# Audio tower: solve in two halves, attention by quadrants, temporal filter in 128-row products, first norm centred by its weights

**Profiler page.** One profiled execution on the slowest core, in us unless ns is written; L12 is line 12 of the kernel. 1 busy time (PEld: TensorE's weight loads), 2 busy tenths in 40 slices (PEclk: granted clock), 3 DMA queues, 4 the chain that ended last, 5 costly groups with the idle time before them and its releaser, 6 DMA issues.

```text
span 1299.2 us, 30380 instructions
## 1 busy us (share of the span) xinstructions
PE 1088.5 (84%) x13760; PEld 672.8 (52%) x13760; DVE 890.8 (69%) x1301; ACT 533.8 (41%) x840; POOL 193.6 (15%) x106
## 2 busy tenths in 40 slices
PE   3879867989999869899789999798888798777786
PEld 2534642557645447455457445475355574543454
DVE  6222579656899666898666898667997578963253
ACT  0236332534346543357443356343375413212252
POOL 2021303051030140020420110510300400000000
PEclk9989986989999999999999999999989898888999
DMA  6000000000000000000000000000000000000000
GB/s 245 9 9 1 2 10 9 3 1 3 10 9 2 3 16 3 9 9 2 2 17 3 9 1 3 17 3 2 1 1 3 16 3 2 1 3 16 0 1 16
DMA packets 5684, 15.20 MB, mean 12 GB/s; under 512 B 464, under 2 KB 3344, under 8 KB 5172
## 3 DMA queue, kind: packets, MB, share of 16 engines
q1 hardware_dynamic: 2496, 10.32, 2.1%
q10 hardware_dynamic: 3060, 2.95, 0.7%
HBM read 10.31 MB, written 2.95 MB: 10 GB/s over the span
## 4 chain that ended last, share of the span: by engine, by line
PE 61%; DVE 19%; ACT 10%; issue 5%; DMA 2%; POOL 1%; ACTq 1%; SPq 0%; DVEq 0%; POOLq 0%
PE fz L669 6%; PE pp L476 6%; DVE PdE L1479 4%; PE fz L550 4%; PE pp L471 4%; PE ff L485 4%; PE ff L476 4%; PE fz L684 3%; PE ff L471 3%; PE pp L466 3%; DVE U L1483 3%; PE fz L738 3%; PE fz L680 3%; PE ff L481 3%; PE pp L930 2%
## 5 line engine op out<-in xcount | busy, mean ns | idle before, releaser
L1479 DVE TENSOR_TENSOR PdE<-U,wkv 128x64 f32<-128x64 f32 (+28 forms) x174 | 132.5, 762 | 3.0
L1483 DVE TENSOR_REDUCE U<-PdE 128x32 f32<-128x64 f32 (+28 forms) x174 | 119.7, 688 | 6.0
L1732 POOL TENSOR_TENSOR arena<-arena,XN 128x960 f32<-128x960 f32 x24 | 58.7, 2464 | 391.3 <-DVE arena L1359 391.3
L969 ACT ACT_TABLE_LOAD x57 | 73.1, 1283 | 57.4 <-PE ff L481 24.3
L466 PE MATMUL pp<-prm 128*128 128x240 f32 x350 | 86.3, 399 | 10.1 <-DVE xcsq L1653 6.4
L476 PE MATMUL pp<-xn,prm 128*128 128x480 f32 x192 | 90.1, 618 | 4.6 <-DVE xn L1306 4.5
L466 PEld LDWEIGHTS pp<-prm 128*128 128x128 f32 x350 | 70.6, 207 | 29.6 <-issue 9.5
L1209 ACT ACTIVATE kx<-xcsq,prm 128x256 f32<-128x256 f32 (+1 forms) x192 | 76.3, 481 | 0.0
L1779 POOL TENSOR_TENSOR S<-S,PL 128x1024 f32<-128x1024 f32 x6 | 12.3, 2054 | 426.4 <-DVE S L1506 426.4
L550 PE MATMUL fz<-Xs,diag 32*32 32x240 f32 x1280 | 72.4, 371 | 0.0
L684 PE MATMUL fz<-arena,wkv 30*32 30x120 f32 x1536 | 68.5, 260 | 0.5 <-DVE arena L1443 0.5
(11 more groups left out here) (248 smaller groups left out, 2220.8 us busy)
## 6 DMA issues: line engine op xcount, KB each, us to landing
x<-x_in SPq DMA_DIRECT2D x12, 256.0 KB, 2.6
out<-kx ACTq DMA_DIRECT2D x18, 128.0 KB
prm<-params_in SPq DMA_DIRECT2D x1, 2156.0 KB, 7.7
wkv<-dft_in SPq DMA_DIRECT2D x1, 1792.0 KB, 17.0
prm<-params_in SPq DMA_DIRECT2D x1, 1636.5 KB, 11.3
wkv<-params_in SPq DMA_DIRECT2D x1, 1001.0 KB, 13.2
out<-kx ACTq DMA_DIRECT2D x6, 96.0 KB
prm<-params_in SPq DMA_DIRECT2D x1, 271.0 KB, 3.5
```

The lines of the kernel that those rows point to most:

```text
L1479: tt_(prod.rearrange("p (e i) n -> p e i n", e=2), Ue[:, :, :, 0:t + 1], M1p[:, :, t, 0:t + 1].unsqueeze(2).broadcast_to([P, 2, HS, t + 1] ...
L1483: v.tensor_reduce(U[:, :, t], prod, AX, ALU.add).then_inc(s("u"), 1)
```

**Old kernel.**

| | before |
|---|---|
| median of 3 executions | 1306.93 us |
| profiled execution: its time / span of the trace | 1300.99 us / 1299.2 us |
| PE busy | 1088.5 us (84%), 13760 matmul instructions |
| DVE busy | 890.8 us (69%), 1301 instructions |
| ACT busy | 533.8 us (41%), 840 instructions |
| POOL busy | 193.6 us (15%) |
| mean granted clock of PE | 0.945 of full speed |

**Reference program.**

```python
h = conv1d(conv1d(x, gauss9, pad=4), w_temporal, stride=4)        # depthwise, 32 taps, 64 channels
h = layernorm(h @ w_proj.T + b_proj) * gamma + beta
# recurrent attention, 16 heads of 16, for every t:
#   s = s * w_t + (s @ a_t)[:, None] * b_t + v_t[:, None] * k_t ;  y_t = s @ q_t
h = h + rwkv(layernorm(h))
h = h + lora_mixture(layernorm(h))                                 # router, top 2 of 6
# self attention over the 16 sequences at each time step, 16 heads of 16:
scores = einsum('bhtd,bhsd->bhts', q, k);  o = softmax(scores) @ v
gate = softmax((relu(x @ W1.T + b1) @ W2.T + b2) @ head_signatures.T)
h = h + (o * gate) @ Wo.T + bo
h = h + real(ifft(fft(layernorm(h)) @ w)) + bias
```

**Modification.** The solve is cut at row 15: rows 1 to 14 as before, then the solved rows are transposed, 128 calls of a 32x32-quadrant matmul (`mid`) carry them into rows 15 to 29, four VectorE operations add them, and rows 16 to 29 take only columns from 15 on. The attention puts four heads' quadrants on the partitions: scores, values, gate logits and the weighted sum become 32-row or 32-column matmuls by quadrant and block, the keys get two masked copies instead of eight, and each tile's weights are turned by one 128-partition transpose. The temporal filter runs on TensorE in all chunks as 128x64 products that take two taps each. The mean over features is subtracted from `w_proj` and `b_proj` once, and the first norm's mean and subtraction are gone. The order list and the fills are new.

```diff
 FILL (calls, all chunks):
-    ln1_mean 6, ln1_var 5, lo 12, wa 9, k1 3, ss 1, GB0 45, rk 5, gn_mean 18, Wo 6, router 1, base1 2, ln3_var 16,
-    W1 7, sc1 36, sc2 51, sc3 19, av2 2, av3 10, ln4_var 7                                        (261)
+    centre 4, ln1_mean 2, ln1_var 1, lo2_0 3, rk 51, G 1, gn_mean 5, gn_var 4, Wo 11, base1 7, W1 4, sc2 3,
+    av0 3, sc3 1, ln4_var 1                                                                       (101)
```

```diff
 # TensorE, temporal filter
-                    for k in range(part * KT // TAP_GROUPS, (part + 1) * KT // TAP_GROUPS):
-                        for q in range(QUADS):
-                            r = slice(32 * q, 32 * q + 32)
-                            last = mm(fz[r, 3, 0:8 * TC], diag[r, k, :], Xs[r, :, k % STRIDE, k // STRIDE:k // STRIDE + TC],
+                    for f in range(2):
+                        for g in range(2):
+                            last = mm(acc[64 * g:64 * g + 64, :, :], diag[:, part, f, :],
+                                      Xs[:, f, 8 * g:8 * g + 8, part:part + TC],
 # TensorE, first norm
-                yield "ln0_mean"
-                stats(ff[:, 0, 0:N], Hf[c % 2], s("f_mean"), s("proj_sb"), c * 2)
 # TensorE, solve
+                yield "mid0"
+                for a in range(2):
+                    for q, b in units():
+                        r, k = slice(32 * q, 32 * q + 32), slice(32 * q, 32 * q + HALF)
+                        last = mm(mid[r, a, b, :, :], U_tok[k, a * B + b, :], M1r[k, :, HALF:, a * B + b],
+                                  start=True, stop=True, skip_group_check=True)
 # TensorE, attention
-                for i, (t0, n) in enumerate(TILES):
-                    last = mm(pp[0:n, 0, 16 * i:16 * i + 16], tsg[:, t0:t0 + n], w("sig", 64), start=True, stop=True)
+                for b in range(BLOCKS):
+                    for q in range(QUADS):
+                        last = mm(pp[32 * q:32 * q + 32, 0, 16 * b:16 * b + 16], tsg[:, 32 * b:32 * b + 32],
+                                  sig2[:, :, 2 * q:2 * q + 8], start=True, stop=True, skip_group_check=True)
-                    for i in tiles:
-                        for k in range(2):
-                            last = mm(vq(i, n), xn[:, k, t0:t0 + n], w2("Wv1", k), start=(k == 0), stop=(k == 1))
+                    for j, b in enumerate(blocks):
+                        for k in range(2):
+                            for q in range(QUADS):
+                                last = mm(pp[32 * q:32 * q + 32, bank, 64 * j:64 * j + 64], xn[:, k, 32 * b:32 * b + 32], ...)
-                    for qd in range(n // 32):
-                        for h in range(2):
-                            last = mm(bank[32 * qd:32 * qd + 32, h * 256:(h + 1) * 256],
-                                      q1[:, h, t0 + 32 * qd:t0 + 32 * qd + 32], kx[:, h, :, 32 * qd:32 * qd + 32], ...)
+                    for b in range(nb):
+                        for h in range(2):
+                            for q in range(QUADS):
+                                last = mm(pp[r, 1, at:at + 64], q1[r, h, cols], kx[r, h, :, cols], ...)
-                    for h in range(16):
-                        last = mm(pp[r:r + 32, 0, at:at + n], Vx[0:n, i, hp, hh, :], PT[0:n, h, 0:n], ...)
+                    for b in range(nb):
+                        for h in range(2):
+                            for e in range(2):
+                                for q in range(QUADS):
+                                    last = mm(pp[r, 0, at:at + 32], Vx[r, 4 * i + b, h, e, :],
+                                              P2[i % 2][r, 4 * b + 2 * h + e, :], ...)
 # ScalarE, attention
-                    for e in range(8):
-                        last = a(kx[:, :, e, 0:n], k1[:, :, t0:t0 + n], ACT.Identity, scale=col("head_mask", e))
+                    for e in range(2):
+                        last = a(kx[:, h, e, :], PB[:, h, :], ACT.Identity, bias=bkm[:, e, h:h + 1], scale=meo[:, e:e + 1])
 # VectorE, filter of chunk 0 and first norm
-                for k in range(KT):
-                        stt(out=to, in0=src, scalar=col("w_temporal", k), in1=to, op0=ALU.mult, op1=ALU.add)
-                yield "ln0_xc"
-                centred(XNh, c * F_NORMS + 1, "f_", H, by_t(bh(ff[:, 0, 0:N])))
 # VectorE, solve
-                for t in range(1, TC):
+                rows = [t for t in range(1, TC) if t != HALF]
+                for n, t in enumerate(rows):
+                    if t == HALF + 1:
+                        v.transpose(U_tok[:, :, :].rearrange("p u e -> p e u"), U[:, :, :]).then_inc(s("u_tok"), 1)
+                        for a in range(2):
+                            W2 = W[:, a * B:(a + 1) * B, HALF:]
+                            for e in range(2):
+                                stt(out=W2, in0=mid[:, a, :, e, :], scalar=meo[:, e:e + 1], in1=W2, op0=ALU.mult,
+                                    op1=ALU.add).then_inc(s("w2"), 1)
+                        v.transpose(U[:, :, HALF:TC].rearrange("p e t -> p t e"), W[:, :, HALF:]...)
+                    first = 0 if t < HALF else HALF
+                    k = t + 1 - first
-                    tt_(prod.rearrange("p (e i) n -> p e i n", e=2), Ue[:, :, :, 0:t + 1],
-                        M1p[:, :, t, 0:t + 1].unsqueeze(2).broadcast_to([P, 2, HS, t + 1]), ALU.mult)
+                    tt_(prod.rearrange("p (e i) n -> p e i n", e=2), Ue[:, :, :, first:t + 1],
+                        M1p[:, :, t, first:t + 1].unsqueeze(2).broadcast_to([P, 2, HS, k]), ALU.mult)
                     v.tensor_reduce(U[:, :, t], prod, AX, ALU.add).then_inc(s("u"), 1)
 # VectorE, attention: turn of the weights
-                    for qd in range(n // 32):
-                        r = slice(32 * qd, 32 * qd + 32)
-                        last = v.transpose(PT[r, :, r], P1[r, i % 2, :, :])
+                    v.transpose(P2[i % 2][:, 0:g], P1[i % 2][:, 0:g]).then_inc(s("P2"), 1)
 # VectorE, once: centring of the projection
+                v.tensor_reduce(cen[:, 0:1], wp, AX, ALU.add)
+                ts(cen[:, 0:1], cen[:, 0:1], 1.0 / D, None, ALU.mult)
+                ts(wp, wp, cen[:, 0:1], None, ALU.subtract)
```

More of the change, by code:

```diff
@@ L30 @@
 TAP_GROUPS = 8
+PHASES = 2
+HALF = 15
 F32 = mybir.dt.float32
@@ L65 @@
 STAGES = {
[L66 to L69, removed]
+    "setup": "diag centre fold fold_base folds fold_m fold_sb",
+    "conv": "smooth0 shift smooth_sb0 smooth1 smooth_sb1 " + " ".join(f"taps{k}" for k in range(TAP_GROUPS)) + " conv_sb",
+    "light": """proj proj_sb ln0_sq ln0_var ln0_std ln0_out ln0_affine ln1_mean ln1_xc ln1_sq ln1_var
         ln1_std ln1_out""",
@@ L76 @@
         aco1 ace1 ut""",
-    "late": " ".join(f"s{t}" for t in range(1, TC)) + " utok UQ0 yq0 st0 UQ1 yq1 st1 sn snew",
+    "late": " ".join(f"s{t}" for t in range(1, HALF)) + " utok1 mid0 w2_0 mid1 w2_1 ut2 "
+            + " ".join(f"s{t}" for t in range(HALF + 1, TC)) + " utok UQ0 yq0 st0 UQ1 yq1 st1 sn snew",
     "light_back": """G G_sb gn_mean gn_xc gn_sq gn_var gn_std gn_out bonus gated Wo h1
@@ L95 @@
[L95 to L99, removed]
@@ L105 @@
[L105 to L109, removed]
@@ new lines @@
+    ln1_sq ln1_out fold_m ln1_std @1 shift smooth_sb0 @0 xx @1 smooth0 @0 mix lo lo2_0 lo_sb @1 smooth_sb1 @0
+    tmp0 lo2_1 tmp1 lo2_2 xm1 tmp2 lo2_3 xm0 tmp3 @1 smooth1 @0 xm2 wa fold_sb k1 xm3 wa_sb @1 taps0 @0 k1_sb z
+    mask z_sb @1 taps1 @0 z_abs kp z_log @1 taps2 taps3 @0 k_sb kkr0 km0 @1 taps4 @0 mk_sb0 lsig @1 taps5 @0
+    kk_sq0 kkr1 km1 ld @1 taps6 taps7 @0 r mk_sb1 kk_sq1 wm @1 conv_sb @0 r_sb cum ss ek rn kkn g1 norm vp Pd k2
+    g1_sb v_sb am0 am_sb0 am1 GB0 am_sb1 mix0 aqe kmix bw sq sa sk rkp vt rkv pl gbm0 rk gbe0 GB1 kt rkb bt gbm1
@@ new lines @@
+    taps0 @0 s18 @1 k1_sb z @0 s19 @1 z_sb @2 taps1 @1 z_abs @0 s20 @1 kp z_log @0 s21 s22 s23 @2 taps2 @0 s24
+    @2 taps3 @1 k_sb @0 s25 @1 km0 @0 s26 @2 taps4 @1 mk_sb0 kkr0 @2 taps5 @1 lsig kk_sq0 km1 @0 s27 @1 ld @2
+    taps6 taps7 @1 kkr1 r @0 s28 @1 mk_sb1 @0 s29 @1 kk_sq1 wm r_sb cum ss @2 conv_sb @1 ek rn @0 utok @1 g1
+    norm @0 UQ0 yq0 @1 Pd g1_sb vp @0 st0 @1 v_sb kkn am0 am_sb0 @0 G_sb @1 am1 @0 UQ1 @1 am_sb1 mix0 kmix @0
+    gn_mean yq1 st1 sn snew gn_xc gn_sq @1 bw k2 @0 gn_var @1 sq sa rk @0 gn_std @1 sk aqe rkp @0 gn_out bonus
@@ new lines @@
+    @3 taps1 @0 p2 av0 z1 sc3 o0 e2 @1 s19 @0 t1 @2 z z_sb @0 av1 @2 z_abs @1 s20 @0 p3 @2 kp @0 o1 z2 e3 @2
+    z_log @0 t2 @3 taps2 @2 k_sb @1 s21 @0 av2 z3 @3 taps3 @0 o2 @1 s22 @3 taps4 @0 t3 @2 km0 @1 s23 @0 av3 @2
+    kkr0 @1 s24 @3 taps5 @0 o3 @2 mk_sb0 lsig @0 Wo1 @1 s25 @2 kk_sq0 @1 s26 @2 ld km1 @0 h3 ln4_mean @2 mk_sb1
+    @1 s27 @3 taps6 @2 kkr1 @3 taps7 @0 ln4_xc @2 kk_sq1 r @3 conv_sb @0 ln4_sq @1 s28 @0 h_bias @2 wm r_sb @0
+    ln4_var @2 cum ss @0 ln4_std @1 s29 @0 res_h0 @2 rn @0 res_h1 @2 ek @1 utok @2 g1 norm @1 UQ0 @0 ln4_out @2
@@ new lines @@
```

(160 more changed lines are left out.)

501 lines of the change are left out of this document (236 added, 265 removed).

**Predicted.** TensorE was taken to bound most of the kernel (61% of the chain). 1307 - 40 (VectorE) - 14 (ScalarE) + 14 (TensorE: +131 - 29 - 11 - 77) gave 1265 us after rounding down; range 1205 to 1325 us.

**Effect.** The kernel now needs 5.4% less time.

The kernel after takes 1234.54 us (median of 4, 1233.26 to 1241.63) against 1307.11 us before: ratio 0.946, 95% interval 0.941 to 0.952. The profiled execution took 1235.11 us, its span is 1233.4 us.

What follows compares the result with a forecast made beforehand.

Steps and rivals of the forecast that it cites:

- The range and the side: Whole kernel: 1265 us, 1205 to 1325 us in 8 of 10 cases; faster by over 1% 0.62, slower by over 1% 0.21.
- VectorE's work: Solve 71 us less, weights' turns 46 us less; with chunk 0's taps and one centring about 140 us of 891 less.
- What that is worth: VectorE's 140 us, taken at the share of its busy time on the chain (247 of 891), gain 40 us.
- The temporal filter: On TensorE, two column groups instead of four quadrants: 72.4 us for five chunks becomes about 43 us for six.
- The fills: On TensorE, fills fall from 522 to 202 instructions, counted as 77 us less.
- The short quadrant instructions: On TensorE, 1,336 new ones per chunk at 27 ns take 216 us; old attention forms 85 us; net +131 us.
- 14 us by ScalarE: ScalarE drops some 60 us of key copies, worth 14 us at its own share of the chain (130 of 534).
- The norm's mean: On TensorE, the norm's mean gives 11 us.
- The slower side: Removed fills give nothing back, short instructions cost 30 ns or more on TensorE's path: 1335 us; slower by over 1% 0.21.

**Why the prediction was right in its range and wrong in its terms.**

The measured 72 us (1307.11 to 1234.54 us, ratio 0.946) come from three cuts. Each was put back alone in the kernel after; its cost is given by the ratio to the kernel before that ran beside it, with an interval of about 14 us to each side. The old 32x32 temporal filter costs 28 us (1266.95 us), the one-piece solve 30 us (1271.36 us), the old attention 16 us (1254.21 us); all three together 95 us (1335.11 us). The solve gains by relieving VectorE and the filter by relieving TensorE. The attention relieves VectorE and ScalarE at once and also gives the turned weights a second tile, which was not separated. Some 25 us are lost again in the rest of the change: with the three cuts missing it is 2% slower than the old kernel.

- **The range and the side.** Forecast 1265 us, 1205 to 1325 us, faster with 0.62; measured 1234.54 us. The side and the range held, the middle was 30 us too high.
- **VectorE's work** was forecast 140 us lower: the solve from 252 us to 158 us plus 23 us for the transpose and additions of the cut, the weights' turns from 63 us to 17 us. Measured: 84.3 + 73.6 = 157.9 us plus 11.9 + 11.2 = 23.1 us, and 16.1 us. VectorE in all is busy 151 us less. This step was right.
- **What that is worth** was priced at VectorE's average share of the chain of work that ended last, 28 us for each 100 us of busy time. The one-piece solve, with 72 us more work on VectorE and 4 us less on TensorE, would cost 20 us by that. It costs 30 us (36 us by the profiled spans), 42 for each 100. So the price looks low for the solve, though 20 us lie within the interval. The old attention, with 52 us more on VectorE and 65 us more on ScalarE, would cost 30 us by the average shares and costs 16 us (20 us by spans). For the two together the average came out near: 50 us against 46 to 56 us. An average share says nothing of where the work lies. Chain in order of time, kernel before, in a stretch where it runs through the solve and the attention on VectorE and hardly through TensorE (start us, us, what):

```profile
744.42 0.68 DVE PdE L1479
...
745.12 0.77 DVE U L1483
...
764.33 0.69 DVE xcsq L1653
765.02 0.91 DVE PdE L1479
765.96 0.99 DVE U L1483
```

Yet TensorE did not stand still there. Busy time by window (us; then TensorE, its weight loads, VectorE, ScalarE, GpSimd, granted clock, DMA):

```profile
743.00:772.00 29.00, 28.08 (x176) 14.08 (x174) 28.18 (x47) 16.43 (x33) 6.43 (x5) 1.00 0.00 1
```

TensorE was busy 28.1 of the 29 us as well, 1.9 us of it with fills. So a place on the chain does not show how much a cut on VectorE alone gains there, and how much of the solve's gain comes from such stretches is not shown.

- **The temporal filter** was forecast to fall from 72.4 us for five chunks to 43 us for six. Measured 48.6 us; in the same kernel the old form takes 86.8 us for six. TensorE's busy time counted nearly in full (29 us busy, 28 us of time). Right, 6 us short in the size.
- **The fills** (matmuls whose results nobody reads) were counted as 77 us that TensorE gets back; 320 instructions fewer at the pace named would be 79 us. Their busy time did fall by 78 us (126 us to 47.7 us), but it was worth nothing: without any fills the old kernel takes 1320.03 us, ratio 1.012, and the new one 1233.41 us, as with them. This term was wrong in kind: a fill fills a gap that another engine ends, so here it had no price. Taking fills away also went with a lower granted clock (0.945 to 0.888 in the old kernel).
- **The short quadrant instructions** (the 32-row and 32-column matmuls of the new attention and of the cut solve) were priced at 27 ns each, 216 us in all, 131 us more than the old forms. They are busy 135 us, with the gaps in their supply about 171 us, so 50 us (86 us) more than the 85 us of the old forms (28.0 us for the weighted sum, the two groups below and 6.0 us for the gate logits). By group they take 10 to 25 ns each. The 27 ns was the pace of matmuls of 120 columns, and the row that seemed to bear it out (1536 instructions in 46.0 us, 30 ns) is a group that runs interleaved with another. The chain in order of time of the kernel before has two paces for the two groups together. From 1143.3 to 1146.8 us, at a granted clock of 0.52 (mostly the lower level, 1.2 GHz), sixteen take 0.42 us, 26 ns each; behind that, at the full 2.4 GHz, sixteen take 0.22 us, 13.8 ns each. The old forms' groups, then the two paces:

```profile
L876 PE MATMUL pp<-kx,q 128*32 128x256 f32 x360 | 26.1, 385 | 0.0
L855 PE MATMUL pp<-prm,xn 128*128 128x256 f32 (+1 forms) x96 | 24.8, 408 | 0.0
```

```profile
1145.94 0.31 PE fz L738 x8
1146.25 0.11 PE fz L742 x8
...
1147.20 0.16 PE fz L738 x8
1147.36 0.06 PE fz L742 x8
```

- **The step that failed most** is the one that follows from this price. Added up from its own terms, the forecast had the solve and the attention as a loss of 85 us: 32 us gained by VectorE's 117 us and 14 us by ScalarE, against 131 us more on TensorE. They gain 30 and 16 us. Put back in the kernel after, they change TensorE's whole busy time by only 4 and 3 us.
- **Why the sum still came near** is luck in part. The fills were 77 us too hopeful and the short instructions 45 to 81 us too dear, and the two nearly cancel. With the fills at nothing and the short instructions at their measured 50 us, the same sum gives 1263 us (1307 - 40 - 14 + 50 - 29 - 11). No run splits the 29 us that are then left to the measured time.
- **The norm's mean** was forecast to give TensorE 11 us; its group fell from 21.9 to 11.2 us busy. Right in busy time; what it is worth in time was not measured alone.
- **The new order of work and its smaller set of fills** were not priced as a cost. With all three cuts undone, what is left of the change makes the kernel 2% slower than before (1335.11 us against 1302.65 us for the kernel before beside it, interval of the ratio 1.011 to 1.028). Fewer fills may be a good part of that: removing all of them cost the old kernel 1.2%. What the order alone costs stays open.
- **The slower side** was to come from short instructions of 30 ns and fills that give nothing back. The second half came true, the first did not.

What the short instructions cost beyond their busy time: "issue" on the chain rose from 5% of 1299 us (65 us) to 8% of 1233 us (99 us), some 34 us more in which TensorE waits for its own instructions.

**What to carry to other kernels.**

Give nothing for removed filler matmuls: here taking out 126 us of them cost 1.2%, and the granted clock fell with them. Do not price added instructions by a row whose group runs interleaved with another, or whose clock is not known; here the same pair of groups ran at 26 and at 13.8 ns. An engine's average share of the chain came out near for two cuts together (50 us against 46 to 56 us) and was 10 and 14 us off for each alone, about the noise of such a difference. When one engine is relieved, later cuts can pay in full on the engine that then holds the chain; here 29 us of TensorE were worth 28 us. The old operations in the new order, with the new fills, were 2% slower than in their own. So undo parts within one order when their worth is to be told apart.

**What the hardware showed unexpectedly.**

Short quadrant matmuls run faster than their supply. Timeline of TensorE in the kernel after, weighted sum of one tile (start us, us, what, [idle before]):

```profile
1195.24 1.67 PE L942 MATMUL pp<-xcsq,Vx 32*32 32x32 f32 x123 [0.34 <-DVE xcsq L1750]
1198.55 0.25 PE L942 MATMUL pp<-xcsq,Vx 32*32 32x32 f32 x5 [1.64 <-issue]
```

123 matmuls start and end in 1.67 us, 13.6 ns each, at a mean granted clock of 0.63; then nothing for 1.64 us, with nothing waited for, and then the last 5 of the 128. Counted from the first matmul to the one behind the gap that is 3.31 us, as long as 128 quadrant matmuls of 120 columns take without any gap (3.41 us for x128 in the chain of the kernel before). Such gaps, up to 2.1 us long, stand inside the short groups above, except the gate logits, and add 36 us there. Where they follow one another they lie 128 matmuls apart, also across two groups (here 128, then 38 + 89 = 127). The kernel before has them too, 11.5 us in all ahead of its products of 32 columns in the recurrence. TensorE, kernel after:

```profile
1044.12 1.30 PE L894 MATMUL pp<-prm,xn 128*32 128x64 f32 x74
1046.85 1.99 PE L894 MATMUL pp<-prm,xn 128*32 128x64 f32 x128 [1.42 <-issue]
1050.59 0.76 PE L894 MATMUL pp<-prm,xn 128*32 128x64 f32 x38 [1.75 <-issue]
1051.28 1.39 PE L754 MATMUL fz<-arena,U_tok 15*32 15x30 f32 x89
1054.61 0.70 PE L754 MATMUL fz<-arena,U_tok 15*32 15x30 f32 x36 [1.94 <-issue]
```

The Trainium skill, page "Runtime: NRT & Kernel Launch", section "Instruction fetch mechanics", says that an engine's instructions are refilled in blocks of 16 KiB, 256 instructions, and that crossing a block is mostly hidden. The count fits: 128 matmuls with their 128 weight loads are 256 instructions, and the instruction queue moved 2.52 MB in 154 packets (16 KiB each) against 1.77 MB in 108 before. That the cost is hidden does not hold for this trace. That the refill is the cause was not tested by a run.

The Trainium skill, page "TensorE: Matmul & The Clock Gate", section "Wait — 56ns, not 53.3ns?", gives a floor of about 25 ns from start to start however few the columns. For matmuls of 32 columns in different quadrants this trace shows 13.6 ns (the 123 above); the measurement decides.

With all fills taken out of the kernel before, the granted clock fell from 0.945 to 0.888 of the full 2.4 GHz and the time rose by 1.2%; in the kernel after it fell from 0.902 to 0.884, and the time stayed the same.
